# Spreading four indirect transfers over four steps, and taking the value products ahead of the pre-scores

### Which function is being tuned?

```python
h = _layernorm(x) * (1 + ca) + sa
std_logits = einsum('bhqd,bhkd->bhqk', q, k) * scale
incidence = einsum('bqhp,bkhp->bhqk', read_lines, J_write)
logits = std_logits + incidence * decays**diffs * bias_scale      # causal mask follows
out = einsum('bhqk,bhkd->bqhd', softmax(logits), v)
x = x + ga * (out @ w_out.T + b_out)
h = _layernorm(x) * (1 + cb) + sb
top_vals, top_idx = top_k(h @ Wg, 2)                              # 8 experts, 2 per token
y_e = (silu(h @ W1[e]) * (h @ W2[e])) @ W3[e]
x = x + gb * sum over e of y_e * softmax(top_vals)[e]
```

### What was edited?

The four indirect transfers, sent together in step 4, are sent one at the end of each of the steps 4, 5, 6 and 7 of GpSimd's program. The waits ahead of the first stay in step 4. On TensorE, the value products of steps 0 and 4 come right after the incidences of the step, ahead of the pre-scores and of all small jobs; the jobs `v` and `out` go from the place ahead of the pre-scores to the place behind them. On ScalarE the copy of `pv` to `headT` comes earlier in these two steps, ahead of the small evictions, and in step 0 the copy that makes `line_part` goes behind them.

```diff
-    (0, 0, "v", 1, 1), (0, 1, "norm", 3, 0),
+    (0, 1, "v", 1, 1), (0, 1, "norm", 3, 0),
...
-    (4, 0, "out", -1, 0), (4, 1, "norm2", -2, 1),
+    (4, 1, "out", -1, 0), (4, 1, "norm2", -2, 1),
...
+                        if p == 0 and live(b - 1):
+                            values_out(b - 1, 1 - par, 6)
+                        if p == 4 and live(b):
+                            values_out(b, par, 2)
                         jobs(b, par, p, 0)
                         pb, pp = prescore(b, p)
                         if live(pb):
                             prescores(pb, par if p < 1 else 1 - par, pp)
                         jobs(b, par, p, 1)
-                        if p in (2, 4, 6) and live(b):
+                        if p in (2, 6) and live(b):
                             values_out(b, par, p - 2)
-                        if p == 0 and live(b - 1):
-                            values_out(b - 1, 1 - par, 6)
                         jobs(b, par, p, 2)
...
                             exponentials(b, p)
+                        if p == 4 and live(b + 3):
+                            squared(b + 3)
+                        if p == 0 and live(b - 1):
+                            heads_out(b - 1, 1)
+                        if p == 0 and live(b + 1):
+                            evacuate("v", b + 1, 1 - par)
+                        if p == 4 and live(b):
+                            heads_out(b, 0)
+                        small = [(name, off) for slot, _, name, off, bk in JOBS if slot == p and live(b + off)]
+                        for name, off in small:
+                            if name[:-1] != "head" and name not in ("route", "rank", "v", "norm2"):
+                                evacuate(name, b + off, (par + off) % 2)
                         if p == 0 and live(b + 2):
                             wait(act, line_decayed, b + 2)
                             wait(act, lines_stored, b + 1)
                             nc.scalar.activation(line_part[:, 0, :], line_val[:], ACT.Copy).then_inc(line_high.sem, 1)
...
                         if p == 4 and live(b - 3):
                             count_run(b - 3)
-                            scatter(b - 3, 1 - par)
+                            scatter_ready(b - 3)
...
+                        if p >= 4 and live(b - 3):
+                            scatter(b - 3, 1 - par, p - 4)
...
-                def scatter(jb, par):
+                def scatter_ready(jb):

                     wait(pool, used["back"], jb)
                     wait(pool, numbered, jb)
                     wait(pool, slots_ready, jb)
                     wait(pool, probs, jb)
                     settle(pool, pool_settled)
-                    for t in range(NT):
-                        for k in range(2):
-                            nc.gpsimd.indirect_dma_start(
-                                xg[0:E * CAP, :], bass.IndirectOffsetOnAxis(slot_i[:, t, k:k + 1], 0),
-                                stage[par][:, t, k, :], None).then_inc(scattered.sem, 16)
+
+                def scatter(jb, par, n):
+
+                    t, k = n // 2, n % 2
+                    nc.gpsimd.indirect_dma_start(
+                        xg[0:E * CAP, :], bass.IndirectOffsetOnAxis(slot_i[:, t, k:k + 1], 0),
+                        stage[par][:, t, k, :], None).then_inc(scattered.sem, 16)
```

More of the change, by code:

```diff
@@ L1053, in body @@
                             nc.scalar.activation(line_part[:, 0, :], line_val[:], ACT.Copy).then_inc(line_high.sem, 1)
[L1054 to L1063, removed]
                         if p == 1 and live(b - 2):
@@ L1078, in body @@
                             nc.scalar.activation(dim_part[:, 0], dim_val[:], ACT.Copy).then_inc(dim_high.sem, 1)
-                        if p == 4 and live(b):
-                            heads_out(b, 0)
                         if p == 4 and live(b - 2):
```

### What does the profiler show before the change?

How to read it: one execution, slowest core, us unless ns; L and a number is a source line. 1 busy time by engine, 2 the same in 40 slices (tenths; PEclk the granted TensorE clock), 3 DMA queues, 4 the chain that set the end, 5 groups by cost and what they waited for, 6 DMA issues and landing times. The chain is left out here.

```text
span 1334.0 us, 33836 instructions
## 1 busy us (share of the span) xinstructions
PE 1044.8 (78%) x9409; PEld 813.0 (61%) x9410; DVE 900.9 (68%) x2382; ACT 733.1 (55%) x1612; POOL 843.6 (63%) x1493
## 2 busy tenths in 40 slices
PE   2368988887888888888888878888762688888766
PEld 1246766666666666666666666666551576777652
DVE  5038877777777787777777777778775355555446
ACT  2336766666666666666666666666442344444430
POOL 6557777777777777777777777776334255555450
PEclk9989989898898899889898898989995799999998
DMA  9166565454455545445554544555311422222219
GB/s 269 35 167 163 138 170 138 124 138 132 118 130 160 141 124 146 125 118 138 162 135 127 138 124 118 131 151 155 100 32 40 126 77 73 74 72 73 70 51 368
DMA packets 205989, 169.09 MB, mean 127 GB/s; under 512 B 56944, under 2 KB 183408, under 8 KB 205808
## 3 DMA queue, kind: packets, MB, share of 16 engines
q1 hardware_dynamic: 194400, 143.21, 39.9%
q0 software_dynamic: 8704, 18.04, 4.4%
q10 hardware_dynamic: 2832, 7.20, 1.4%
HBM read 90.81 MB, written 76.78 MB: 126 GB/s over the span
## 5 line engine op out<-in xcount | busy, mean ns | idle before, releaser
L1037 ACT ACTIVATE PT<-sc 128x768 f32<-128x768 f32 x256 | 207.7, 811 | 254.4 <-DVE sc L793 240.4
L805 DVE TENSOR_REDUCE peak<-pre 128x6 f32<-128x768 f32 x256 | 243.7, 952 | 86.8 <-PE pre L647 84.9
L793 DVE TENSOR_TENSOR sc<-sc,tt 128x512 f32<-128x512 f32 x256 | 177.3, 693 | 91.6 <-remote 47.7
L1522 POOL DMA_INDIRECT yab<-y_out,xt x136 | 131.8, 969 | 137.9 <-DVE y_out L1468 102.3
L632 PE MATMUL sc<-queries,KT 128*128 128x256 bf16 x512 | 149.4, 292 | 58.5 <-ACT PT L1037 45.0
L1204 POOL DMA_INDIRECT xg<-stage,slot_i x128 | 127.8, 998 | 95.7 <-DVE stage L896 61.1
L826 DVE TENSOR_TENSOR tt<-inc,decay 128x512 f32<-128x512 f32 x256 | 174.5, 682 | 11.9 <-remote 11.1
L647 PE MATMUL pre<-causal,identb 128*128 128x256 bf16 x512 | 149.2, 291 | 0.0
L634 PE MATMUL sc<-identb,causal 128*128 128x256 bf16 x512 | 148.4, 290 | 0.0
L646 PE MATMUL pre<-KT,queries 120*128 120x256 bf16 x512 | 148.3, 290 | 0.0
L645 PE MATMUL pre<-KT,queries 120*128 120x128 bf16 x512 | 119.1, 233 | 11.7 <-DVE peak L805 5.5
(11 more groups left out here) (263 smaller groups left out, 2832.4 us busy)
## 6 DMA issues: line engine op xcount, KB each, us to landing
KT<-kq_rows SPq DMA_DIRECT2D x64, 480.0 KB
queries<-kq_rows SPq DMA_DIRECT2D x64, 336.0 KB
kq_rows<-dim_part SPq DMA_DIRECT2D x64, 192.0 KB, 4.5
kq_rows<-line_part SPq DMA_DIRECT2D x64, 144.0 KB
QI<-kq_rows SPq DMA_DIRECT2D x64, 144.0 KB
xt<-xg SPq DMA_DIRECT2D x136, 65.0 KB
kq_rows<-dim_part SPq DMA_DIRECT2D x64, 128.0 KB, 4.4
kq_rows<-line_part SPq DMA_DIRECT2D x64, 96.0 KB
```

The lines of the kernel that those rows point to most:

```text
L793: nc.vector.tensor_tensor(diag, diag, tt[p % 2][:], ALU.add).then_inc(added.sem, 1)
L805: nc.vector.reduce_max(peak[half][:, i:i + 2, 0:3], pre[:, :, 0:3 * P].rearrange("p n (g k) -> p n g k", g=3), AX.X)\
L1037: nc.scalar.activation(PT[p % 4][:], sc[:, :, 0:3 * P], ACT.Exp).then_inc(exped.sem, 1)
L1522: nc.gpsimd.indirect_dma_start(yab, bass.IndirectOffsetOnAxis(xt[r][:, D:D + 1].bitcast(i32), 0), y_out[r % 8][:], None).then_inc(y_sent[r ...
```

### What were the times without the change?

| | before |
|---|---|
| median of 3 runs | 1346.19 us (1342.3 to 1349.14) |
| profiled execution, its own time | 1335.81 us |
| span of that execution | 1334.0 us |
| mean granted TensorE clock | 0.921 |
| TensorE matmul busy | 1044.8 us (78%) |
| VectorE busy | 900.9 us (68%) |
| GpSimd busy | 843.6 us (63%) |
| ScalarE busy | 733.1 us (55%) |
| indirect transfers of the attention stage (L1204) | 128, mean 998 ns |
| exponentials (L1037) | 256, mean 811 ns, idle before them 254.4 us |

### What happened to the run time?

The kernel now needs 4.3% less time.

The changed kernel takes 1287.86 us (median of 4 runs, 1284.79 to 1291.31). The kernel before took 1345.2 us beside it (1342.3 to 1349.14, 4 runs). The ratio is 0.9573, with a 95% interval of 0.9537 to 0.9609, so 57 us are gone.

A forecast was written before the change was run, and what follows sets the result against it. The prediction took the attention stage to be bound by scores, addition and exponential through one `sc` buffer, with no engine full. Regaining 32 x 1.05 = 34 us gave 1312 us, 8 in 10 between 1282 and 1345.

The forecast's parts named there:

- The hole after the fourth step's exponential costs too much: Attention stage, exponential of step 4 to that of step 5: 5.31 us, 1.9 us too long, read as the transfer burst's price.
- The size of the excess: Attention stage, step 4 to 5: 5.31 us against 3.4 us for the other seven, so 1.9 us too long a batch.
- Spread transfers find slack in their steps: GpSimd, steps 4 to 7: spread transfers should each find slack; 1.0 to 1.1 us a batch back, 34 us in all.
- The reordering is worth 0.2 us a batch: Value products and pre-scores: moving them removes no work but frees `pv` and `headT` earlier, perhaps 0.2 us a batch.
- The other side, a fixed price of each transfer: Each transfer delays the ring 0.5 us anywhere; extra stalls cost 0.4 us a batch, giving 1359 us; chance of slower 0.12.
- the ring: Attention stage: scores, addition and exponential through the one `sc` buffer, claimed to bound it at 3.62 us a step, 29.0 us a batch.

### Why was the prediction right in its direction, and too careful in its size?

The prediction was 1312 us with a range of 1282 to 1345 us; the kernel took 1287.86 us. Its sum laid the whole gain, 34 us, on the spreading, which alone gave 22 us. The rest of the 57 us came from the reordering, which had been put at 0.2 us a batch, 6 us in all, and left out of the sum. So two misses of opposite sign stand behind a time inside the range, and that is in part luck.

**The hole after the fourth step's exponential costs too much: right.** The prediction read from the trace that one step of a batch was longer than the others, and laid it to the four back-to-back indirect transfers. Over 25 batches the interval from the exponential of step 4 to that of step 5 had a mean of 5.70 us before. With the transfers spread alone it fell to 3.31 us, with the changed kernel's four transfers moved together to the end of step 7 it was 3.31 us as well, and the addition that followed the burst there waited 2.29 us for scores that the trace shows as long done. So the burst causes the late hand-over from TensorE.

**The size of the excess was taken too small.** The prediction compared one batch's 5.31 us with an average of 3.4 us of the other steps, 1.9 us of excess. The mean hole was 5.70 us, and the steps behind it were part of its price: with the transfers spread the intervals from 4 to 0 sum to 12.66 us, against 16.90 us before. That is 4.24 us a batch. The clock has a part in it. In one batch before, TensorE's matmuls were busy for 1.07 of the 3 us in which the long step ended, and then the granted clock was 0.50, which is 1.2 GHz, for 4 us (PE, PEld, DVE, ACT, POOL, then clock, DMA):

```profile
533.00:536.00 3.00, 1.07 (x9) 0.99 (x10) 0.92 (x2) 1.83 (x4) 2.36 (x6) 0.86 0.45 119
536.00:540.00 4.00, 3.72 (x24) 2.54 (x28) 3.40 (x8) 1.83 (x5) 3.07 (x7) 0.50 0.00 0
```

The two steps behind the hole had a mean clock of 0.65 and 0.68 before and took 3.24 and 4.24 us; with the transfers spread alone both had 1.00 and took 2.63 and 3.41 us. No run changes the clock by itself, so how much of this is its doing is not shown. The Trainium skill, "TensorE: Matmul & The Clock Gate", section "What's actually happening", describes these two levels and lays the lower one to idleness. The trace agrees, with 0.50 behind the hole and a mean of 0.91 before and 0.97 after between 200 and 950 us.

**Spread transfers find slack in their steps: wrong.** They don't wait for anything, but they stand ahead of GpSimd's other work. The last one delays GpSimd's decay of the line values, for which ScalarE's first copy of step 0 waits, 2.61 us in one batch. That copy held the evictions and the next exponential behind it on ScalarE, and a projection on TensorE that stands ahead of later scores, 2.82 us. With the transfers spread alone the four intervals from step 0 to step 4 grew by 3.76 us a batch, and the kernel gained 22 us only (ratio 0.9843).

**The reordering is worth 0.2 us a batch: wrong, and this is the step of the sum that failed most.** Reordered alone, with the four transfers left together, the kernel took 1297.31 us, ratio 0.9652: 47.5 us, or 1.5 us a batch. The prediction asked what work the reordering removes, which is none, and not which work it takes out of the way of a delay. It does two things. In step 4 it puts the value products ahead of the burst, so that the scores of the next step are not queued behind them when hand-overs from TensorE become late. Reordering step 4 alone, with the transfers together, gives the same ratio, 0.9664. That it does so in this way is read from the timelines: the same edit also moved a projection on TensorE and a copy on ScalarE, and no run parts the three. In step 0 it puts ScalarE's copy that waits for GpSimd behind the evictions; with the transfers spread, that one move took the ratio from 0.9843 to 0.9570, the whole of the full change's 0.9573.

**The main cause.** The kernel before lost about 2.4 us a batch, and more in the steps behind, because four back-to-back indirect transfers made TensorE's results late just when value products and scores of the next step were due. The change removes the loss twice over, by parting the transfers and by moving the work out of their way, and it pays for the first with a chain through GpSimd that the moved copy keeps short. The two parts overlap: alone they give 22 us and 47.5 us, together 57 us, not 70 us. What came back in the full change is visible: from step 0 to 1 the interval rose from 2.63 us to 4.23 us, and from 3 to 4 from 3.11 us to 4.35 us, where the scores wait for the transfer of the row maxima 42.1 us in 27 times. The interval from 4 to 5 is 3.97 us in it, and not the 3.31 us of the transfers spread alone; what holds those 0.66 us no run shows.

**The other side, a fixed price of each transfer, fell.** It had each transfer delay the ring by the same amount wherever it stands. With the transfers spread alone, one in each of the steps 4 to 7, the intervals from 4 to 0 sum to 12.66 us, 4.24 us less than with all four in step 4. With the changed kernel's order and no transfer there until the end of step 7 they sum to 12.54 us, and in the changed kernel itself to 13.33 us. So even in the same order the single transfers cost 0.79 us at most, and not 0.5 us each.

**What stays open.** The runs show that TensorE's results reach the other engines late during a burst, by up to 2.6 us in the trace of the kernel before. They don't show whether TensorE then computes slower, or whether its finished work is announced late. The trace gives TensorE's starts at full pace there; the ends are modelled. The Trainium skill says so too ("Perfetto Trace Analysis", section "Tensor Engine Instruction (MATMUL, LD_WEIGHTS)"): the end shown is an estimate, and the semaphore goes out later, when PSUM has acknowledged. By that account the lateness of these hand-overs can't be seen in TensorE's own rows, which is how this trace behaves: it is seen in the 1.89 us that VectorE idles ahead of the addition, and in the 1.16 us that ScalarE idles ahead of its copy of value products shown as done.

### What carries over to other kernels?

When one step of a regular loop is longer than the rest and the wait in it has no named releaser, look at what another engine is doing at that time, even one that takes no part in the step: moving a burst or parting it is a cheap trial. A run of equal items that is spread out goes ahead of other work on its engine at every new place, so list what waits for that engine there, and put those waits last in the program of the engine that has them. Judge a reordering by what it takes out of the reach of a delay, not by the work it removes, and run each part of a combined change alone, since two parts may cure the same loss.

### What did the runs show of the hardware that was not expected?

A cast of 16 elements a partition on VectorE took 175 ns as a rule before (median of 26) and 662 ns after (median of 28), with no change to it. In the changed kernel it overlaps GpSimd's subtraction and ends with it. In the timeline after:

```profile
515.44 1.15 POOL L1146 TENSOR_TENSOR dim_rest<-dim_val,dim_part 128x512 f32<-128x512 f32 x1
...
515.98 0.65 DVE L915 CAST topf<-topi 128x16 f32<-128x16 uint32 x1
```

The Trainium skill, "SBUF — State Buffer", section "Who interferes with whom", says that a cast on VectorE can take the port pair which it shares with GpSimd, and that the later of the two then waits for the whole of the other's instruction. The trace agrees: 515.98 + 0.65 = 516.63 us, beside 515.44 + 1.15 = 516.59 us. It costs about 0.5 us of VectorE a batch. The same section gives TensorE ports of its own, so a port lock would not explain why TensorE's results are late behind a burst of transfers, and no run here does.
